# Two 3x3 convolutions with group norm: three-slot rings for the split halves, and 28 instead of 26 steps of y kept on the chip

## The chip, the cores and the metric

The kernel runs on one core of one Trainium2 chip. The metric is the device time of one execution in microseconds (us), as the median of several executions. A core has TensorE (PE in the rows; PEld is its weight load), VectorE (DVE), ScalarE (ACT), GpSimd (POOL) and SyncE (SP); DMAs are issued here by SP and POOL, and in the set-up by ACT, and all share 16 DMA engines.

## The reference

Eight images of 8 channels, 1024 by 1024, in float32. Each of two layers normalises over 4 groups of 2 channels, convolves 3x3 with padding 1, adds a bias, and adds its own input:

```
def _gn(v, G=4, eps=1e-5):
    g = v.reshape(B_, G, C_ // G, H_, W_)
    m = jnp.mean(g, axis=(2, 3, 4), keepdims=True)
    s = jnp.var(g, axis=(2, 3, 4), keepdims=True)
    return ((g - m) / jnp.sqrt(s + eps)).reshape(v.shape)

x = x + _L0_conv_ref(_gn(x), L0_conv_weight, L0_conv_bias)
x = x + _L1_conv_ref(_gn(x), L1_conv_weight, L1_conv_bias)
```

So layer 1 of an image can't begin before the statistics of the whole output y of its layer 0 are known, and layer 0 not before those of the whole x.

## The kernel before

**Tiles and tasks.** An image is cut into T = 64 steps for each layer. One task is one step of one layer of one image: 48 matmuls (64 x 64 weights on 512 columns, lines L459) into one of two PSUM halves of `conv`. There are 8 x 2 x 64 = 1024 tasks. A step t reads the input groups t and t + 1, so each task needs one new group (the first task of a layer two). Layer 0 takes its steps upwards, layer 1 downwards.

**What a task costs each engine.** The new group comes into `x_in` (layer 0, two buffers, from x) or, for layer 1, from `y_cache` (on the chip) or `y_in` (two buffers, from y in HBM). ACT writes its high half in float16 into `split` (L356, `split_high`), DVE the low half (L667, `split_low`); PE convolves; ACT evacuates PSUM (L392) to `y_out` (stored to y by POOL), to `y_cache`, or to `o_out` (stored to out). DVE takes the moments of each new y (L679), and those of the next image's x from separately loaded chunks `x_rows` (L528). POOL first adds the padding into `x_in` (L719), stores, and copies a column of each layer-1 split into `rim` (L733, `take_rim`).

**Order.** `schedule` lists the tasks; every engine runs its own part of that list in order. Image 0's layer 0 runs alone (64 tasks). Then, for b = 1 to 7, layer 1 of image b-1 and layer 0 of image b alternate for 58 pairs (I number a pair p = 0 to 57: layer 1 step 63 - p, layer 0 step p + 6). Behind the pairs comes what I call a **seam**: 6 layer-1 tasks of image b-1 (steps 5 to 0), and, for b < 7, 6 layer-0 tasks of image b+1 (steps 0 to 5). I call the tasks of a seam e, e+1, ... e+11; e-1 is the last task of the pairs. At the end the 64 layer-1 tasks of image 7 run alone. In the pairs of b = 1 to 6 the chunks of image b+1 are loaded too, about 5 for every 4 pairs from p = 3 to 53; for b = 7 there are none.

**Statistics.** Each image and layer needs a chain in which DVE and PE take turns: A aggregates the moments (DVE), "mean" sums over partitions (PE, L420), D the distances (DVE, L563 or L565), "var" (PE, L424), F some 25 small dependent steps that end in `own` (DVE, L601), "bias" (PE, L433), P publishes factors and weights, B the bias (DVE). Each part stands at a fixed place of the list: at a seam, for the next image's layer 0, D stands on DVE behind the low split of task e+2, var on PE behind the matmuls of task e, F on DVE behind the low split of e+3, and bias on PE behind task e+2. Layer 1's chain follows four tasks later. For image 0 both chains (layer 0 of image 1, layer 1 of image 0) stand in the tasks that run alone, and the last one (layer 1 of image 7) in the last seam: 15 chains in all beside the very first.

**Depth.** LOOK = 3: in program order ACT does `evacuate(n)`, then `split_high(n + 3)`; DVE likewise does the moments of n, then `split_low(n + 3)`, then the chain parts placed at n. `split` is one ring for each layer, and before it writes group number `at` ACT waits until the last task that reads the group `at - RING` of that ring is convolved:

```
if at >= RING:
    act.wait_ge(conv_done, done_with(l, at - RING) + 1)
    if l == 1:
        act.wait_ge(rim_taken, at - RING + 1)
```

**The cache.** `y_cache` holds CACHED = 26 steps of y; SEAM = T - CACHED = 38 is the first step that stays on the chip. Steps below it are stored to y and loaded again. RING = 4 is also the number of buffers for the chunks of x.

Of the kernel before, what the change touches and what calls it, by code (L numbers as in the profile page):

```python
# [7 lines left out]
F16 = mybir.dt.float16  # L8
# [15 lines left out]
LOOK = 3  # L24
RING = 4
FIRST_RING = 8
CHUNKS = 64
CACHED = 26
OWN_C, OWN_M, OWN_AM, OWN_W, OWN_R, OWN = 0, 1, 2, 3, 4, 5
# [92 lines left out]
def conv_preact_program(nc, x, x_rows, band, delta, bias, ones, mask, own_mask, pad_mask, out, out_edge):  # L122
# [18 lines left out]
    def place(layer, image, g):  # L141

        return IN_GROUPS * image + (g if layer == 0 else T - g)
# [22 lines left out]
    with ExitStack() as ctx:  # L166
        def sb(name, shape, dt):
            return ctx.enter_context(nc.sbuf_tensor(name, shape, dt))
# [9 lines left out]

        split = [sb(f"split{l}", [P, RING, 2, LANES, PAIRS + 1], F16) for l in range(2)]

# [91 lines left out]
        def half_of(layer, image, g, half):  # L272
            slot = place(layer, image, g) % RING
            return split[layer][:, slot, half, :, layer:PAIRS + 1]
# [56 lines left out]
        def _(act):  # L331
# [6 lines left out]
            def split_high(k):  # L338
                l, b = k.layer, k.image
                for g in new_groups(k):  # L340
                    at = place(l, b, g)
                    if g == new_groups(k)[0] and k.step in (0, T - 1):
                        act.wait_ge(params_ready[l], b + 1)
                    if l == 0:
                        act.wait_ge(padded, at + 1)
                    elif cached(l, g):
                        act.wait_ge(evac_done, number[Task(0, b, g - 1)] + 1)
                    else:
                        n = load_place(b, g)
                        act.wait_ge(y_loaded[n % 2], 16 * transfers(n))  # L350
                    if at >= RING:
                        act.wait_ge(conv_done, done_with(l, at - RING) + 1)
                        if l == 1:
                            act.wait_ge(rim_taken, at - RING + 1)
                    of = 0 if l else b % 2
                    nc.scalar.activation(half_of(l, b, g, 0), source(l, b, g), ACT.Identity,  # L356
                                         scale=factor[l][:, of:of + 1]).then_inc(high_done[l], 1)
# [56 lines left out]
        def _(pe):  # L414
# [24 lines left out]
            def convolve(n, k):  # L439
# [8 lines left out]
                for i, (g, dg) in enumerate(order):  # L448
                    slot = place(l, b, g) % RING
                    for part, (weights, half) in enumerate(((w_high, 0), (w_low, 0), (w_high, 1))):  # L450
# [46 lines left out]
        def _(dve):  # L497
# [106 lines left out]
            def publish(l, b):  # L604
# [14 lines left out]
                else:  # L619
                    link(1, nc.vector.tensor_tensor(pad_y[:, :], own[1][:, OWN_C:OWN_C + 1],  # L620
                                                    own[1][:, OWN_M:OWN_M + 1], ALU.mult))
                    beside = [split[1][:, :, half, :, 0] for half in range(2)]
                    nc.vector.tensor_scalar(beside[0], zeros[:, 0:RING * LANES].rearrange("p (s l) -> p s l", s=RING),
                                            pad_y[:, 0:1], None, ALU.add)
# [3 lines left out]
                    nc.vector.scalar_tensor_tensor(  # L628
                        beside[1], zeros[:, 0:RING * LANES].rearrange("p (s l) -> p s l", s=RING),
                        pad_y[:, 0:1], beside[0], ALU.add, ALU.subtract)  # L630
# [73 lines left out]
        def _(pool):  # L704
# [22 lines left out]
            def take_rim(k):  # L727
                for g in new_groups(k):
                    at = place(1, k.image, g)
                    pool.wait_ge(low_done[1], at + 1)  # L730
                    if g == T and k.image > 0:
                        pool.wait_ge(rim_conv, k.image)
                    nc.gpsimd.tensor_copy(rim[:, :, :, g, 0], split[1][:, at % RING, :, :, PAIRS]  # L733
                                          ).then_inc(rim_taken, 1)
# [141 lines left out]
```

## Time and profile before

| what | value |
|---|---|
| median of 3 runs | 3458.54 us (3448.04 to 3460.95) |
| the profiled execution, its own time | 3448.99 us |
| its span | 3447.2 us |
| mean granted TensorE clock | 0.950 |
| PE / DVE / ACT / POOL busy, share of the span | 84% / 78% / 67% / 24% |
| DMA: moved, mean rate | 1145.68 MB, 332 GB/s |
| DMA queue time as a share of 16 engines' span | 56.7% (SP's queue), 31.2% (POOL's) |

Busy shares are means over stages that differ. The stages here are: image 0 alone (to about 490 us), seven stretches of pairs with six full seams between them, the last seam (from about 3174 us) and the last 64 tasks. A row of the timeline gives a start, a duration, the engine, the line of the kernel and the operation with what it writes and reads; idle time stands in brackets with what ended it. The `y_cache` evacuations of an image begin with its step 38, so they mark places in the list.

### The profile page before, as it was taken

The numbers are of one execution on the slowest core, as the hardware profiler recorded it, in microseconds if no ns is written. First come the engines' busy times: TensorE is split into PE (matmuls) and PEld (weight loads), VectorE is DVE, ScalarE is ACT, GpSimd is POOL, SyncE is SP. The second block draws the span as 40 slices with busy tenths as digits, with TensorE's granted clock in tenths as the row PEclk, the third lists the DMA queues.
The fourth block names the chain that finished last, engine by engine and source line by source line (L and its number), as shares of the span: only waits on it lengthen the run. The fifth ranks groups of instructions, "written<-read, shape, count | busy, mean of one in ns | idle before, by whom it ended". The sixth has DMA issues, their size and how long they took to land.

```text
span 3447.2 us, 111813 instructions
## 1 busy us (share of the span) xinstructions
PE 2884.0 (84%) x50080; PEld 1539.2 (45%) x50080; DVE 2693.5 (78%) x3789; ACT 2311.5 (67%) x2097; POOL 824.7 (24%) x1893
## 2 busy tenths in 40 slices
PE   0356679898998989889898988989898989999886
PEld 0123345454544454444444454445454545555443
DVE  9467979798888878888897878889797987777432
ACT  0134557676777767777676767778576767887665
POOL 0011013222322222222232223222232223322221
PEclk9779989999999999999999999999899999999898
DMA  9479759998899969999899979999799988998386
GB/s 395 148 276 338 250 180 395 406 401 300 330 398 408 386 235 391 403 397 336 291 394 410 391 258 354 402 404 375 245 392 411 402 287 277 335 343 292 148 273 237
DMA packets 315218, 1145.68 MB, mean 332 GB/s; under 512 B 35696, under 2 KB 35952, under 8 KB 314736
## 3 DMA queue, kind: packets, MB, share of 16 engines
q1 hardware_dynamic: 194816, 705.26, 56.7%
q0 software_dynamic: 118912, 432.59, 31.2%
q8 instruction: 391, 6.41, 0.7%
q10 hardware_dynamic: 1008, 0.68, 0.1%
q14 instruction: 91, 0.75, 0.1%
HBM read 705.85 MB, written 432.54 MB: 330 GB/s over the span
## 4 chain that ended last, share of the span: by engine, by line
DMA 39%; DVE 29%; PE 18%; ACT 7%; issue 2%; POOL 1%; SPq 0%; ACTq 0%; DVEq 0%; POOLq 0%
DMA x_in<-x 35%; PE conv L459 18%; DVE split L667 14%; ACT split L356 6%; DVE x_moments L528 6%; DVE y_moments L679 5%; DMA y_in<-y 3%; POOL x_in L719 1%; DMA out<-o_out 1%; DVE mv_x L544 1%; ACT y_out L392 1%; DVE mv_y L548 1%; DMA y<-y_out 1%; ACT y_cache L392 0%; ACT o_out L392 0%
## 5 line engine op out<-in xcount | busy, mean ns | idle before, releaser
L459 PE MATMUL conv<-split,w_high 64*64 64x512 f16 x32768 | 2291.0, 389 | 339.8 <-ACT y_out L392 228.0
L459 PEld LDWEIGHTS conv<-split,w_high 64*64 64x64 f16 x32768 | 998.1, 109 | 1235.4 <-ACT y_out L392 296.6
L459 PE MATMUL conv<-split,w_low 64*64 64x512 f16 x16384 | 1299.8, 387 | 0.0
L667 DVE SCALAR_TENSOR_TENSOR split<-x_in,factor,split 128x1026 f16<-128x1026 f32 x520 | 665.3, 1281 | 460.1 <-ACT split L356 453.7
L356 ACT ACTIVATE split<-x_in,factor 128x1026 f16<-128x1026 f32 x520 | 596.0, 1148 | 604.2 <-POOL x_in L719 596.3
L392 ACT ACTIVATE o_out<-conv,shift,undo 128x1024 f32<-128x1024 f32 x504 | 603.9, 1198 | 194.9 <-PE conv L459 162.2
L459 PEld LDWEIGHTS conv<-split,w_low 64*64 64x64 f16 x16384 | 518.3, 109 | 422.9 <-issue 44.1
L528 DVE BATCH_NORM_STATS2 x_moments<-y_cache 128x6 f32<-128x512 f32 x1024 | 644.1, 679 | 8.4 <-DMA y_cache<-x_rows 7.6
L719 POOL TENSOR_TENSOR x_in<-x_in,pads 128x4 f32<-128x4 f32 x520 | 206.2, 397 | 1517.9 <-DMA x_in<-x 1465.2
L667 DVE SCALAR_TENSOR_TENSOR split<-y_in,factor,split 128x1024 f16<-128x1024 f32 x312 | 396.7, 1272 | 141.4 <-ACT split L356 141.1
L392 ACT ACTIVATE y_out<-conv,shift,undo 128x1024 f32<-128x1024 f32 x304 | 363.0, 1194 | 89.6 <-PE conv L459 61.5
L679 DVE BATCH_NORM_STATS2 y_moments<-y_out 128x6 f32<-128x512 f32 x608 | 389.2, 682 | 41.0 <-ACT y_out L392 40.5
L743 POOL DMA_DIRECT2D out<-o_out x512 | 290.2, 567 | 487.1 <-ACT o_out L392 472.4
L356 ACT ACTIVATE split<-y_in,factor 128x1024 f16<-128x1024 f32 x312 | 355.7, 1140 | 64.3 <-DMA y_in<-y 49.9
L667 DVE SCALAR_TENSOR_TENSOR split<-y_cache,factor,split 128x1024 f16<-128x1024 f32 x208 | 263.3, 1270 | 34.8 <-ACT split L356 34.8
L679 DVE BATCH_NORM_STATS2 y_moments<-y_cache 128x6 f32<-128x512 f32 x416 | 266.0, 681 | 18.1 <-ACT y_cache L392 17.7
L392 ACT ACTIVATE y_cache<-conv,shift,undo 128x1024 f32<-128x1024 f32 x208 | 248.5, 1195 | 43.0 <-PE conv L459 42.9
L746 POOL DMA_DIRECT2D y<-y_out x304 | 164.8, 542 | 452.5 <-ACT y_out L392 439.1
L356 ACT ACTIVATE split<-y_cache,factor 128x1024 f16<-128x1024 f32 x208 | 235.7, 1138 | 13.8 <-DVE w_low L646 13.8
L733 POOL COPY rim<-split 128x4 f16<-128x4 f16 x520 | 137.0, 264 | 87.1 <-DVE split L667 86.9
L420 PE MATMUL stat<-mv_x,ones_sb 128*128 128x4 f32 x16 | 4.5, 350 | 130.7 <-DVE mv_x L544 130.7
L356 ACT ACT_TABLE_LOAD x1 | 1.3, 1283 | 104.7 <-POOL x_in L724 104.7
(67 smaller groups left out, 362.6 us busy)
## 6 DMA issues: line engine op xcount, KB each, us to landing
x_in<-x SPq DMA_DIRECT2D x520, 513.0 KB, 6.8
y_cache<-x_rows SPq DMA_DIRECT2D x512, 512.0 KB, 8.1
out<-o_out POOLq DMA_DIRECT2D x512, 512.0 KB, 6.8
y<-y_out POOLq DMA_DIRECT2D x304, 512.0 KB, 7.1
y_in<-y SPq DMA_DIRECT2D x304, 512.0 KB, 6.7
y_end<-y_cache POOLq DMA_DIRECT2D x8, 512.0 KB, 5.9
y_in<-y_end SPq DMA_DIRECT2D x8, 256.0 KB, 2.9
y_in<-y_end SPq DMA_DIRECT2D x16, 128.0 KB, 4.2
```

What stands on the lines that cost most here:

```text
L356: nc.scalar.activation(half_of(l, b, g, 0), source(l, b, g), ACT.Identity, scale=factor[l][:, of:of + 1]).then_inc(high_done[l], 1)
L392: nc.scalar.activation(to, conv[:, n % 2, :, :], ACT.Identity, scale=undo[l][:, of:of + 1], bias=shift[l][:, of:of + 1]).then_inc(evac_don ...
L459: last = pe.matmul(conv[lane * HALF:(lane + 1) * HALF, n % 2, h, :], weights[l][ks, of, dg, dn, :], split[l][ks, slot, half, lane, dn:dn + ...
L528: last = nc.vector.bn_stats(x_moments[:, at:at + 6], buffer[:, lane, :])
L544: last = nc.vector.bn_aggr(mv_x[:, g, :], x_moments[:, g * size:(g + 1) * size])
L548: link(1, nc.vector.bn_aggr(mv_y[:, :], y_moments[:, :]))
L667: nc.vector.scalar_tensor_tensor(half_of(l, b, g, 1), source(l, b, g), factor[l][:, of:of + 1], half_of(l, b, g, 0), ALU.mult, ALU.subtrac ...
L679: last = nc.vector.bn_stats(y_moments[:, at:at + 6], src)
L719: ins = nc.gpsimd.tensor_tensor(ends, ends, pads[:, b % 2, 4 * variant:4 * variant + 4].rearrange("p (l e) -> p l e", l=LANES), ALU.add)
L733: nc.gpsimd.tensor_copy(rim[:, :, :, g, 0], split[1][:, at % RING, :, :, PAIRS]).then_inc(rim_taken, 1)
L743: pool.dma_start(out[b, t, :, :, :], o_out[:, m % 2, :, :]).then_inc(o_stored[m % 2], 16)
L746: pool.dma_start(y[b, t, :, :].rearrange("p (l n) -> p l n", l=LANES), y_out[:, m % 2, :, :]).then_inc(y_stored[m % 2], 16)
```

## The change

The rings `split` get three slots instead of four (a new constant SPLITS; RING stays 4 for the chunks), and CACHED goes from 26 to 28, so SEAM from 38 to 36. The waits of `split_high` look back three groups instead of four. The order in which the engines take tasks is the same.

```diff
@@ -23,9 +23,10 @@
 HEAD = 6
 LOOK = 3
 RING = 4
+SPLITS = 3
 FIRST_RING = 8
 CHUNKS = 64
-CACHED = 26
+CACHED = 28
@@ -176,7 +177,7 @@
-        split = [sb(f"split{l}", [P, RING, 2, LANES, PAIRS + 1], F16) for l in range(2)]
+        split = [sb(f"split{l}", [P, SPLITS, 2, LANES, PAIRS + 1], F16) for l in range(2)]
@@ -270,7 +271,7 @@
         def half_of(layer, image, g, half):
-            slot = place(layer, image, g) % RING
+            slot = place(layer, image, g) % SPLITS
             return split[layer][:, slot, half, :, layer:PAIRS + 1]
@@ -348,10 +349,10 @@
-                    if at >= RING:
-                        act.wait_ge(conv_done, done_with(l, at - RING) + 1)
+                    if at >= SPLITS:
+                        act.wait_ge(conv_done, done_with(l, at - SPLITS) + 1)
                         if l == 1:
-                            act.wait_ge(rim_taken, at - RING + 1)
+                            act.wait_ge(rim_taken, at - SPLITS + 1)
@@ -446,7 +447,7 @@
-                    slot = place(l, b, g) % RING
+                    slot = place(l, b, g) % SPLITS
...
-                    nc.gpsimd.tensor_copy(rim[:, :, :, g, 0], split[1][:, at % RING, :, :, PAIRS]
+                    nc.gpsimd.tensor_copy(rim[:, :, :, g, 0], split[1][:, at % SPLITS, :, :, PAIRS]
```

The rest of the diff puts SPLITS for RING where DVE fills the padding column of the layer-1 ring.

**First place: SP's loads in the middle of the pairs of image 1.** SP's queue before; `x_rows` are the chunks, `y_in<-y` the loads of stored y:

```order
L299 DMA x_in<-x 128x1026 [waits low_done0]
L310 DMA y_in<-y 128x1024 [waits y_stored1]
L293 DMA y_cache<-x_rows 128x1024 [waits chunk_done]
L299 DMA x_in<-x 128x1026 [waits low_done0]
L310 DMA y_in<-y 128x1024 [waits y_stored0]
L293 DMA y_cache<-x_rows 128x1024 [waits chunk_done]
L299 DMA x_in<-x 128x1026 [waits low_done0]
L310 DMA y_in<-y 128x1024 [waits y_stored1,low_done1]
```

And the same stretch of the changed kernel:

```order
L300 DMA x_in<-x 128x1026 [waits low_done0]
L294 DMA y_cache<-x_rows 128x1024 [waits chunk_done]
L300 DMA x_in<-x 128x1026 [waits low_done0]
L294 DMA y_cache<-x_rows 128x1024 [waits chunk_done]
L300 DMA x_in<-x 128x1026 [waits low_done0]
L311 DMA y_in<-y 128x1024 [waits y_stored1]
```

The first two loads of y are gone, and the first that is left stands two pairs later. POOL loses two stores y<-y_out for each image in the same way: 16 loads and 16 stores less in all.

**Second place: ACT at the first seam.** `split1` is the ring of layer 1, `y_cache` the evacuation of task e-1, and the `o_out` behind it those of e and e+1. Before:

```order
L392 ACTIVATE y_cache<-conv,shift0,undo0 128x1024 [waits chunk_done,y_end_stored,low_done1,conv_done]
L356 ACTIVATE split1<-y_in,factor1 128x2x512 [waits rim_taken,conv_done,y_loaded1]
L392 ACTIVATE o_out<-conv,shift1,undo1 128x1024 [waits o_stored0,conv_done]
L356 ACTIVATE split1<-y_in,factor1 128x2x512 [waits rim_taken,conv_done,y_loaded0]
L392 ACTIVATE o_out<-conv,shift1,undo1 128x1024 [waits o_stored1,conv_done]
```

And of the changed kernel:

```order
L393 ACTIVATE y_cache<-conv,shift0,undo0 128x1024 [waits chunk_done,y_end_stored,low_done1,conv_done]
L357 ACTIVATE split1<-y_in,factor1 128x2x512 [waits rim_taken,conv_done,y_loaded1]
L393 ACTIVATE o_out<-conv,shift1,undo1 128x1024 [waits o_stored0,conv_done]
L357 ACTIVATE split1<-y_in,factor1 128x2x512 [waits rim_taken,conv_done,y_loaded0]
L393 ACTIVATE o_out<-conv,shift1,undo1 128x1024 [waits o_stored1,conv_done]
```

No row moved; only the value of `conv_done` that each split waits for did. The split of task e+2 (first of them) waited for the matmuls of e-2, and now waits for those of e; that of e+3 for those of e and now e+1.

**Third place: DVE at the first seam**, which is the same in both kernels but for the line numbers (here those of before). The split rows are the low halves for tasks e+2 and e+3; L556 to L563 are part D, and from L573 part F:

```order
L667 SCALAR_TENSOR_TENSOR split1<-y_in,factor1,split1 128x2x512 [waits high_done1]
L556 TENSOR_TENSOR diff0<-mv_x,stat0 128x4 [waits mean_summed0]
L561 TENSOR_TENSOR square0<-diff0 128x4 [waits chain0]
L563 TENSOR_TENSOR spread0<-square0,mv_x 128x4 [waits chain0]
L667 SCALAR_TENSOR_TENSOR split1<-y_in,factor1,split1 128x2x512 [waits high_done1]
L573 TENSOR_SCALAR var_eps0<-stat0 128x4 [waits var_summed0]
```

Nothing moved here either: D stands behind the low half of e+2, and F behind that of e+3, in both kernels.

## Rows read from the trace of the kernel before

**Rows 1.** Page, DMA issues: KB each, median us from issue to landing.
```profile
y<-y_out POOLq DMA_DIRECT2D x304, 512.0 KB, 7.1
y_in<-y SPq DMA_DIRECT2D x304, 512.0 KB, 6.7
```

**Rows 2.** Windows: us, busy us (count) per engine, PEclk, DMA share, GB/s.
```profile
545.00:613.00 68.00, 62.20 (x1140) 32.38 (x1136) 60.29 (x78) 51.72 (x49) 21.09 (x48) 1.00 1.02 397
613.00:690.00 77.00, 65.56 (x1144) 32.84 (x1140) 61.27 (x78) 52.79 (x49) 19.91 (x48) 0.95 1.02 405
...
2930.00:3160.00 230.00, 230.00 (x4260) 126.67 (x4256) 167.10 (x178) 200.63 (x178) 67.33 (x155) 1.00 0.92 331
```

**Rows 3.** Timeline of ACT, image 1 beside image 0: start us, us, operation.
```profile
546.75 1.19 ACT L392 ACTIVATE y_out<-conv,shift,undo 128x1024 f32<-128x1024 f32 x1
...
615.11 1.19 ACT L392 ACTIVATE y_out<-conv,shift,undo 128x1024 f32<-128x1024 f32 x1
...
695.00 1.20 ACT L392 ACTIVATE y_cache<-conv,shift,undo 128x1024 f32<-128x1024 f32 x1 [2.27 <-PE conv L459]
```

**Rows 4.** Timeline of ACT, image 3 beside image 2.
```profile
1336.53 1.19 ACT L392 ACTIVATE y_out<-conv,shift,undo 128x1024 f32<-128x1024 f32 x1
...
1405.17 1.19 ACT L392 ACTIVATE y_out<-conv,shift,undo 128x1024 f32<-128x1024 f32 x1
...
1482.85 1.19 ACT L392 ACTIVATE y_cache<-conv,shift,undo 128x1024 f32<-128x1024 f32 x1
```

**Rows 5.** Timeline, all engines, first seam; idle before and its releaser in brackets.
```profile
833.35 1.15 ACT L356 ACTIVATE split<-y_in,factor 128x1024 f16<-128x1024 f32 x1 [1.14 <-DMA y_in<-y]
...
835.60 0.59 PE L420 MATMUL stat<-mv_x,ones_sb 128*128 128x4 f32 x2 [4.64 <-DVE mv_x L544]
...
836.60 1.27 DVE L667 SCALAR_TENSOR_TENSOR split<-y_in,factor,split 128x1024 f16<-128x1024 f32 x1
...
838.17 0.16 DVE L563 TENSOR_TENSOR spread<-square,mv_x 128x4 f32<-128x4 f32 x1
...
840.16 0.39 PE L424 MATMUL stat<-spread,ones_sb 128*128 128x4 f32 x2
840.29 1.20 ACT L392 ACTIVATE o_out<-conv,shift,undo 128x1024 f32<-128x1024 f32 x1 [5.79 <-PE conv L459]
...
842.57 1.28 DVE L667 SCALAR_TENSOR_TENSOR split<-y_in,factor,split 128x1024 f16<-128x1024 f32 x1 [4.24 <-ACT split L356]
...
843.32 1.20 ACT L392 ACTIVATE o_out<-conv,shift,undo 128x1024 f32<-128x1024 f32 x1 [0.79 <-PE conv L459]
...
848.86 0.17 DVE L601 TENSOR_REDUCE own<-kept 128x5 f32<-128x20 f32 x1
...
849.09 1.14 PE L433 MATMUL stat<-own,band_sb 64*64 64x1 f32 x13 [3.23 <-DVE own L601]
...
849.09 1.15 ACT L356 ACTIVATE split<-y_in,factor 128x1024 f16<-128x1024 f32 x1 [1.97 <-DMA y_in<-y_end]
...
855.77 1.21 ACT L392 ACTIVATE o_out<-conv,shift,undo 128x1024 f32<-128x1024 f32 x1 [5.53 <-PE conv L459]
```

**Rows 6.** Windows, 10 us of the first seam, columns as in Rows 2.
```profile
850.00:860.00 10.00, 8.83 (x105) 5.22 (x104) 9.17 (x10) 4.21 (x5) 2.97 (x6) 0.70 0.43 170
```

**Rows 7.** Timeline of ACT, first steps of image 2.
```profile
870.21 1.20 ACT L392 ACTIVATE y_out<-conv,shift,undo 128x1024 f32<-128x1024 f32 x1 [0.67 <-issue]
871.31 1.14 ACT L356 ACTIVATE split<-x_in,factor 128x1026 f16<-128x1026 f32 x1
874.97 1.21 ACT L392 ACTIVATE y_out<-conv,shift,undo 128x1024 f32<-128x1024 f32 x1 [2.52 <-PE conv L459]
```

**Rows 8.** Line L433 (PE): idle us before it, and times (both PE queues).
```profile
  DVE own L601: 99.9, 32
```

**Rows 9.** Windows, last phase: splits from y_cache, then from y_in.
```profile
3230.00:3300.00 70.00, 64.93 (x1180) 33.95 (x1176) 30.82 (x24) 53.42 (x49) 19.47 (x50) 1.00 0.55 206
3320.00:3430.00 110.00, 85.47 (x1420) 41.19 (x1412) 38.53 (x30) 68.80 (x61) 22.30 (x60) 0.95 0.85 281
```

More of the change, by code:

```diff
@@ L622, in publish @@
                     beside = [split[1][:, :, half, :, 0] for half in range(2)]
-                    nc.vector.tensor_scalar(beside[0], zeros[:, 0:RING * LANES].rearrange("p (s l) -> p s l", s=RING),
+                    nc.vector.tensor_scalar(beside[0], zeros[:, 0:SPLITS * LANES].rearrange("p (s l) -> p s l", s=SPLITS),
                                             pad_y[:, 0:1], None, ALU.add)
@@ L628, in publish @@
                     nc.vector.scalar_tensor_tensor(
-                        beside[1], zeros[:, 0:RING * LANES].rearrange("p (s l) -> p s l", s=RING),
+                        beside[1], zeros[:, 0:SPLITS * LANES].rearrange("p (s l) -> p s l", s=SPLITS),
                         pad_y[:, 0:1], beside[0], ALU.add, ALU.subtract)
```

## The prediction

> **What bounds the kernel now.** I read the stretches first, because the busy shares of the page mix them. In the pairs of b = 1 to 6 the DMA engines are busy without a break at about 400 GB/s [rows 2]; TensorE is idle for 6 and 11 us of these windows. In the pairs of b = 7, which load no chunks, it is the other way round: DMA share 0.92 and PE busy for all 230 us; 4260 matmuls at 96 a pair are 44.4 pairs, so 5.18 us a pair or 2.59 us a task [rows 2]. Second, I read what one pair costs as its traffic changes. In image 1 the twelve pairs from step 14 to step 26 take 68.4 us (615.11 - 546.75), the twelve from step 26 to 38 take 79.9 us; in image 3 it is 68.6 and 77.7 us [rows 3, 4]. The second dozen is where stores of y and loads of y overlap. Third, the seam: there PE waits for DVE's statistics, with 4.64 us idle ahead of "mean" and 3.23 us ahead of "bias" [rows 5], and all 16 chains together have 99.9 us of such waits ahead of "bias", both PE queues added [rows 8]. The chain of statistics, not the data, sets the time of a seam.
>
> **What the bigger cache takes off.** Each of the 32 transfers is 512 KB [rows 1].
> - Pairs of b = 1 to 6: two stores and two loads less for each, 24 in all. Stores go on to p = 31 and loads begin at p = 25, issued up to one and a half pairs ahead, so the second dozen holds about 8.5 more transfers than the first. 79.9 - 68.4 = 11.5 us is 1.35 us each, 77.7 - 68.6 = 9.1 us is 1.07 us each; 0.524 MB at the 405 GB/s of that window is 1.29 us [rows 2 to 4]. I take 1.2: 24 x 1.2 = **29 us**, ends 26 and 32.
> - Pairs of b = 7: PE-bound [rows 2], so the two stores and two loads there are worth 0.
> - Image 0's two stores: 0 to 2.6, I take 1.5. The last phase has two tasks fed from the cache instead of y_in: 1180 matmuls in 70 us are 2.85 us a task, 1420 in 110 us are 3.72 [rows 9], so 2 x 0.87, about 2; ends 0 and 2.
>
> Together 32.5 us off, ends 26 and 37.
>
> The Trainium skill (DMA: Bandwidth & Descriptors, Where 436 GB/s comes from) says that traffic between HBM and SBUF is held to about 358 GB/s per core. The rows do not agree, with 397 to 405 GB/s. By the page's figure an estimate for the 24 transfers would be 24 x 1.46 = 35 us, which changes no case below.
>
> **What the narrower ring costs.** The new wait is nearly always the matmuls of the task of the same layer two places back.
> - Where the layers alternate, that is task n-1 as ACT comes to the split of n+3, and ACT has just evacuated n, so it costs 0 in all 406 pairs, however slow DMA is.
> - Where one layer runs alone, it is task n+1. Then ACT can split n+3 only when n+1 is convolved, and evacuates n+1 after that. The loop is matmuls 2.59 + split 1.15 + evacuation 1.20 [rows 2, 5] = 4.94 us for two tasks, 2.47 a task: under PE's own 2.59. As a plain throughput limit it binds nowhere, but it takes away the lead.
>
> That lead is used at the statistics. I follow the first seam [rows 5].
> 1. The high split of e+2 ran at 833.35, while PE sat in "mean"; its low half ran at 836.60 and D ended at 838.33, before the matmuls of e did (840.2). So "var" at 840.16 waited for nothing. Now the high split waits for the matmuls of e: 1.15 + 1.28 + 0.5 for D (836.60 + 1.27 to 838.33) and the hand-offs give **3.05 us** in which PE stands at "var". The evacuation of e queues behind this split on ACT, but the next matmuls stand behind "var" anyway. POOL's rim copy and SP's next load of y wait for the low half; the load, 6.7 us [rows 1], still lands before its split is allowed.
> 2. The clock. After 4.64 us idle the matmuls of e took 4.1 us (836.2 to 840.29); after 3.23 us idle those of e+3 took at most 5.5 us (849.09 + 1.14 to 855.77), and that window shows a mean granted clock of 0.70, a mix of 2.4 and 1.2 GHz [rows 5, 6]. Against 2.59 that is 1.5 us, and the whole doubling. The new 3.05 us gap may bring the same to e+1: between 0 and 2.6, and I take **1.3**.
> 3. F starts behind the low half of e+3. Before: own ready at 849.03, which is 5.75 us after the matmuls of e+1 ended (843.28). Now the high split itself starts there: 1.15 + 1.28 + 5.2 for F (843.85 to 849.03) = 7.6. "Bias" is **1.85 us** later still.
>
> So 6.2 us for a chain, ends 4.9 and 7.5. The same positions hold for the layer-0 chains of the six full seams, both chains behind image 0, and the last chain: nine. 9 x 6.2 = **56 us**, ends 44 and 68.
>
> The six layer-1 chains of full seams stand behind splits of a new image, which wait for tasks long done. But the high split of e+5 ran at 849.09 and must now wait for the matmuls of e+3 (855.7); then come an evacuation and two splits before D: I put 0.8 us, ends 0 and 1.2. In the first steps of image 2 the split at 871.31 must wait for the matmuls that end at 874.95 [rows 7]: its x slot is free 3.6 us later, and most of this hides behind the publishing of layer 1's weights; 1.0 us, ends 0 and 2.9. 6 x 1.8 = **11 us**, ends 0 and 25.
>
> The rest: the same first steps behind image 0 (1), the start of the last phase, which splits four groups ahead and has three slots (1), the first tasks of all (1), and 3 us for jitter in the last 64 tasks, where the two-task loop has little to spare: **6 us**, ends 0 and 13.
>
> **Sum.** 56 + 11 + 6 = 73 us on, 32.5 off: +40 us, with ends +7 (44 - 37) and +80 (106 - 26). Against the profiled execution's own 3449.0 us (1.8 above its span) that is 3489. This execution lies near the fastest of the three runs shown, 9.5 below their median, so for the median I forecast 3458.5 + 40, about 3498.
>
> **Rivals.**
> - *The wait is covered (ends faster).* If PE's stalls at the seams were set by something that the split does not feed, only the saved transfers would count: 32.5 off and some 10 on, 3436. It needs the nine chains to lose less than (32.5 - 17 - 6) / 9, about 1 us each. For it: low halves elsewhere run far ahead. Against it: rows 5 show D and F right behind those low halves in DVE's own order, and 3.05 us is a sum of durations. Chance 0.06.
> - *A wash.* The bare waits without a clock penalty and without the second chains: 44 on plus some 5, 32.5 to 37 off, +7 to +17: about 3470. Chance 0.13.
> - *Forecast*, +17 to +60. Chance 0.62.
> - *Heavier.* Either each new gap costs the clock in full and the first steps of each image delay their x loads into the DMA-bound pairs (9 x 1.3 + 6 x 1.9 more, +63), or the saved transfers do not pay, because the pairs with one stream less are held by the round trip of the two x_in buffers (32.5 not gained, +73; against it, that the pairs with more transfers are slower by the price of those transfers, rows 3 and 4). Chance 0.19.
>
> **Chances and range.** Within 0.5%, 17 us, a measurement of this kernel can hardly tell a change from none. Slower: 0.62 + 0.19 and a little of the wash, 0.83; same 0.11; faster 0.06. The range from 3472 to 3526 leaves out the covered case, about half of the wash and a third of the heavier one.
>
> **What the new profile would show.** The rows at each seam: "mean" still 4.6 us idle; "var" with some 3 us idle where it had none, released by the distances; "bias" with 5 us instead of 3.2; ACT's splits released by PE's matmuls. Six seams about 8 us longer each, the tasks behind image 0 some 13, the last seam some 7. The dozen pairs from step 26 to 38 some 4 to 5 us shorter in images 1 to 6, and 62 us for a dozen as before in image 7. HBM traffic down by 16.8 MB. I am wrong if the split of e+2 does not wait for PE, if the dozens don't shorten, or if ordinary pairs lengthen.

## The result, and the profile after

The changed kernel is slower: 3505.88 us median (3500.14 to 3512.5, 4 runs) against 3453.29 us for the kernel before on the same chip, a ratio of 1.0153 with a 95% interval of 1.0117 to 1.0188. On another chip, later, it was 1.0197 (1.0164 to 1.0230). Two single executions, slow at a low granted clock, are left out of all medians and ratios below: one of this later measurement (11198 us, clock 0.262) and one of e11 (3946 us, clock 0.743). I had forecast 3498 us, 40 more than the median before; it was 53 more. The profiled execution took 3511.1 us with a span of 3509.3 us and a mean granted clock of 0.944. The bytes that the DMAs moved fell as they should, from 1145.68 to 1128.90 MB.

To see where the time went I cut both spans at the evacuations that ACT does for the same tasks (start of one to start of the other; the first and the last edge is that of the span):

| stretch | before | changed | difference | forecast |
|---|---|---|---|---|
| start to step 55 of image 0 | 416.6 | 413.7 | -2.9 | -1 |
| from there to step 6 of image 1 (two chains) | 82.5 | 95.9 | +13.4 | +13.4 |
| pairs of b = 1 to 6, six together | 2001.0 | 1973.0 | -28.0 | -29 |
| six full seams, together | 377.3 | 442.4 | +65.0 | +48 |
| pairs of b = 7 | 296.3 | 296.0 | -0.3 | 0 |
| last seam | 48.7 | 59.0 | +10.3 | +7 |
| last 64 tasks | 224.7 | 229.3 | +4.6 | +1 |

The rows give +62 in all, the medians +53: single executions of one kernel here differ by some 10 us, and the profiled one was near the fastest before and near the slowest of the changed kernel. So the stretches are good to a few us each; the six seams of the changed kernel lie between 72.0 and 77.8 us, those before between 61.5 and 63.9.

The first seam, on all engines (start, duration, engine and line, operation, idle time before it and what ended it), beside [rows 5]:

```profile
842.12 0.59 PE L421 MATMUL stat<-mv_x,ones_sb 128*128 128x4 f32 x2 [4.64 <-DVE mv_x L545]
...
846.85 1.15 ACT L357 ACTIVATE split<-y_in,factor 128x1024 f16<-128x1024 f32 x1 [8.11 <-PE conv L460]
...
848.03 1.28 DVE L668 SCALAR_TENSOR_TENSOR split<-y_in,factor,split 128x1024 f16<-128x1024 f32 x1 [4.82 <-ACT split L357]
...
849.61 0.16 DVE L564 TENSOR_TENSOR spread<-square,mv_x 128x4 f32<-128x4 f32 x1
...
849.83 0.59 PE L425 MATMUL stat<-spread,ones_sb 128*128 128x4 f32 x2 [3.09 <-DVE spread L564]
...
855.79 1.15 ACT L357 ACTIVATE split<-y_in,factor 128x1024 f16<-128x1024 f32 x1 [6.70 <-issue]
...
856.97 1.28 DVE L668 SCALAR_TENSOR_TENSOR split<-y_in,factor,split 128x1024 f16<-128x1024 f32 x1 [7.20 <-ACT split L357]
...
863.34 0.17 DVE L602 TENSOR_REDUCE own<-kept 128x5 f32<-128x20 f32 x1
...
863.57 1.15 PE L434 MATMUL stat<-own,band_sb 64*64 64x1 f32 x13 [5.27 <-DVE own L602]
...
869.97 1.15 ACT L357 ACTIVATE split<-y_in,factor 128x1024 f16<-128x1024 f32 x1 [9.33 <-PE conv L460]
```

The high split of e+2 (846.85) now waits 8.11 us and is released by PE, where it ran while PE waited. Its low half follows at 848.03, D ends at 849.77, and "var" stands idle for 3.09 us where it had no wait. The matmuls of e+1 then take from 850.35 to 855.7, 5.3 us. Only then comes the high split of e+3, F ends at 863.51, and "bias" waits 5.27 us instead of 3.23. The split of e+5 waits 9.33 us for PE, and now stands on the way to the second chain. Over the whole run the waits ahead of "bias" grew from 99.9 us [rows 8]:

```profile
  DVE own L602: 130.0, 28
```

and the waits of ACT's splits for PE (us, times), before and of the changed kernel, were

```profile
  PE conv L459: 1.4, 1
...
  PE conv L460: 166.1, 35
```

Of these 35 waits only two, of 1.36 us each, stand within the pairs. Another 83.4 us in 21 waits, none before, are put down to "issue", like the one at 855.79, and two of them stand within the pairs, 1.9 us each.

Windows of the changed kernel (us, busy us and counts of PE, PEld, DVE, ACT and POOL, granted clock, DMA share, GB/s): ten us of that seam, the matmuls of e+1 alone, those at image 0's first chain, then the two dozens of pairs of image 1 that [rows 2] showed:

```profile
850.00:860.00 10.00, 8.29 (x98) 3.79 (x98) 2.75 (x11) 3.84 (x4) 0.86 (x3) 0.72 0.42 119
850.40:855.70 5.30, 5.30 (x53) 2.30 (x56) 0.00 (x0) 0.00 (x0) 0.00 (x0) 0.51 0.62 191
435.30:439.70 4.40, 4.40 (x53) 2.14 (x56) 0.80 (x2) 0.00 (x0) 0.20 (x1) 0.61 0.37 123
556.00:625.00 69.00, 63.72 (x1140) 33.28 (x1136) 60.82 (x77) 53.54 (x49) 21.38 (x50) 0.98 1.01 388
625.00:700.00 75.00, 64.35 (x1148) 33.09 (x1144) 62.24 (x81) 53.06 (x50) 19.67 (x46) 0.98 1.02 410
```

and ACT's evacuations that bound these dozens, beside [rows 3]:

```profile
556.61 1.19 ACT L393 ACTIVATE y_out<-conv,shift,undo 128x1024 f32<-128x1024 f32 x1
...
625.12 1.19 ACT L393 ACTIVATE y_out<-conv,shift,undo 128x1024 f32<-128x1024 f32 x1
...
699.90 1.20 ACT L393 ACTIVATE y_cache<-conv,shift,undo 128x1024 f32<-128x1024 f32 x1 [1.17 <-PE conv L460]
```

The granted clock of 0.72 over 850 to 860 is a mix of the two levels: over the matmuls of e+1 it is 0.51, the lower level, 1.2 GHz. At image 0's first chain it is 0.61, so there the level rose before e+1 was done, and its matmuls took 4.5 us. The pairs are DMA-bound as before, 1.01 to 1.02 busy, but the second dozen takes 74.8 us instead of 79.9; in all six images it is 74.0 to 75.9 instead of 77.4 to 79.9, 3.6 us less in the mean, while the first dozen is 66.7 to 68.9 us, from 68.2 to 69.1.

The first steps of image 2 on ACT, beside [rows 7]:

```profile
886.89 1.15 ACT L357 ACTIVATE split<-x_in,factor 128x1026 f16<-128x1026 f32 x1 [1.71 <-PE conv L460]
887.95 1.19 ACT L393 ACTIVATE y_out<-conv,shift,undo 128x1024 f32<-128x1024 f32 x1
890.61 1.15 ACT L357 ACTIVATE split<-x_in,factor 128x1026 f16<-128x1026 f32 x1 [1.48 <-PE conv L460]
891.67 1.19 ACT L393 ACTIVATE y_out<-conv,shift,undo 128x1024 f32<-128x1024 f32 x1
```

Before, the split at 871.31 waited for nothing and was done 2.5 us ahead of the next evacuation (874.97). Now each split waits for PE, and the next evacuation starts right behind it.

### The profile page after: what moved, and what is told of

It is laid out like the page before. It is cut to its first block, busy times and chain, and to the rows that moved or that the text cites. A ratio compares the mean times of both kernels' runs of the same rounds, so it can differ in the third digit from the quotient of the medians.

```text
span 3509.3 us, 111765 instructions
## 1 busy us (share of the span) xinstructions
PE 2895.2 (83%) x50080; PEld 1526.8 (44%) x50080; DVE 2693.9 (77%) x3789; ACT 2305.7 (66%) x2097; POOL 789.0 (22%) x1877
## 2 busy tenths in 40 slices
DMA packets 310610, 1128.90 MB, mean 322 GB/s; under 512 B 35184, under 2 KB 35440, under 8 KB 310128
## 4 chain that ended last, share of the span: by engine, by line
DMA 37%; DVE 31%; PE 17%; ACT 7%; issue 4%; POOL 1%; SPq 0%; ACTq 0%; DVEq 0%; POOLq 0%
DMA x_in<-x 31%; PE conv L460 17%; DVE split L668 15%; DVE x_moments L529 8%; ACT split L357 6%; DVE y_moments L680 5%; DMA out<-o_out 3%; DMA y_in<-y 2%; DMA y<-y_out 2%; POOL x_in L720 1%; ACT o_out L393 1%; DVE mv_x L545 1%; ACT y_out L393 0%; PE stat L434 0%; ACT y_cache L393 0%
## 5 line engine op out<-in xcount | busy, mean ns | idle before, releaser
L460 PEld LDWEIGHTS conv<-split,w_high 64*64 64x64 f16 x32768 | 983.6, 109 | 1254.4 <-ACT y_out L393 267.7
L668 DVE SCALAR_TENSOR_TENSOR split<-y_in,factor,split 128x1024 f16<-128x1024 f32 x296 | 376.8, 1273 | 194.8 <-ACT split L357 194.4
L357 ACT ACTIVATE split<-y_in,factor 128x1024 f16<-128x1024 f32 x296 | 337.8, 1141 | 225.4 <-PE conv L460 86.0
L680 DVE BATCH_NORM_STATS2 y_moments<-y_out 128x6 f32<-128x512 f32 x576 | 368.9, 682 | 17.7 <-ACT y_out L393 17.3
L393 ACT ACTIVATE y_out<-conv,shift,undo 128x1024 f32<-128x1024 f32 x288 | 343.4, 1193 | 39.4 <-PE conv L460 22.8
L668 DVE SCALAR_TENSOR_TENSOR split<-y_cache,factor,split 128x1024 f16<-128x1024 f32 x224 | 283.9, 1271 | 42.6 <-ACT split L357 42.6
L680 DVE BATCH_NORM_STATS2 y_moments<-y_cache 128x6 f32<-128x512 f32 x448 | 286.4, 681 | 9.1 <-ACT y_cache L393 8.8
L393 ACT ACTIVATE y_cache<-conv,shift,undo 128x1024 f32<-128x1024 f32 x224 | 267.1, 1193 | 23.0 <-PE conv L460 22.8
L357 ACT ACTIVATE split<-y_cache,factor 128x1024 f16<-128x1024 f32 x224 | 254.1, 1138 | 24.1 <-DVE w_low L647 11.3
L434 PE MATMUL stat<-own,band_sb 64*64 64x1 f32 x384 | 25.7, 224 | 61.8 <-DVE own L602 61.8
```

Source lines behind the costliest of these rows:

```text
L393: nc.scalar.activation(to, conv[:, n % 2, :, :], ACT.Identity, scale=undo[l][:, of:of + 1], bias=shift[l][:, of:of + 1]).then_inc(evac_don ...
L434: last = pe.matmul(stat[l][lane * HALF:(lane + 1) * HALF, 8 + col:9 + col], band_sb[0:HALF, of, n // 2, n % 2, :], own[l][0:HALF, OWN_AM:O ...
L460: last = pe.matmul(conv[lane * HALF:(lane + 1) * HALF, n % 2, h, :], weights[l][ks, of, dg, dn, :], split[l][ks, slot, half, lane, dn:dn + ...
L668: nc.vector.scalar_tensor_tensor(half_of(l, b, g, 1), source(l, b, g), factor[l][:, of:of + 1], half_of(l, b, g, 0), ALU.mult, ALU.subtrac ...
L680: last = nc.vector.bn_stats(y_moments[:, at:at + 6], src)
```

## The experiments

The ratio is that to the kernel before on the same chip (the changed kernel's row is its first measurement). The chips differ from row to row by up to 0.3%, so rows are best compared by their ratios. "Seam" is the mean over the six full seams of the profiled execution.

| kernel | median us | ratio (95% interval) | image 0's chains | six pairs stretches, mean | seam | last seam |
|---|---|---|---|---|---|---|
| before | 3453.3 | 1 | 82.5 | 333.5 | 62.9 | 48.7 |
| changed | 3505.9 | 1.0153 (1.0117 to 1.0188) | 95.9 | 328.8 | 73.7 | 59.0 |
| e1: three slots, 26 steps | 3548.4 | 1.0281 (1.0257 to 1.0304) | 96.7 | 331.4 | 75.4 | 57.6 |
| e2: four slots, 28 steps | 3427.5 | 0.9922 (0.9897 to 0.9947) | 82.5 | 328.1 | 63.5 | 48.3 |
| e3: changed, D and F ahead | 3459.1 | 1.0020 (1.0006 to 1.0035) | 84.2 | 330.5 | 68.8 | 49.0 |
| e4: before, D and F ahead | 3452.2 | 1.0001 (0.9987 to 1.0015) | 80.8 | 332.6 | 64.0 | 44.5 |
| e5: changed, gap filled | 3495.4 | 1.0118 (1.0100 to 1.0136) | 91.3 | 329.8 | 71.4 | 55.1 |
| e6: layer 0 four, layer 1 three | 3504.1 | 1.0137 (1.0116 to 1.0158) | 82.0 | 329.1 | 73.8 | 58.8 |
| e7: layer 0 three, layer 1 four | 3457.9 | 1.0006 (0.9991 to 1.0021) | 95.7 | 328.5 | 66.5 | 49.4 |
| e8: four slots, 30 steps | 3397.9 | 0.9842 (0.9822 to 0.9863) | 81.9 | 324.3 | 63.4 | 49.4 |
| e9: e8 with D, F and A ahead | 3390.6 | 0.9840 (0.9812 to 0.9867) | 81.0 | 323.1 | 65.1 | 44.8 |
| e11: changed, D, F and A ahead | 3476.9 | 1.0093 (1.0065 to 1.0121) | 84.7 | 328.9 | 71.6 | 49.4 |
| e12: e8 with parts of the chains moved | 3375.5 | 0.9794 (0.9770 to 0.9819) | 79.4 | 321.5 | 62.1 | 45.6 |

### The two halves of the change, apart: e1 and e2

```diff
 SPLITS = 3
-CACHED = 28
+CACHED = 26
```

> Only the ring is narrowed to three slots; the cache stays at 26 steps. Theory (the ring costs at the statistics of the seams, and the saved transfers pay about 1.2 us each on their own): 3453 + 53 + 30, so about 3536 us, 2.4% over before, and the profile shows the same 3.1 us ahead of var and 5.2 us ahead of bias as the changed kernel. Rival (the bigger cache does not pay; the ring alone costs 53): about 3506 us.

It came out at 1.0281, some 95 us over before, against 83 forecast. PE at its first seam:

```profile
856.64 0.39 PE L425 MATMUL stat<-spread,ones_sb 128*128 128x4 f32 x2 [3.08 <-DVE spread L564]
...
869.31 1.14 PE L434 MATMUL stat<-own,band_sb 64*64 64x1 f32 x13 [5.28 <-DVE own L602]
```

The same 3.08 and 5.28 us as with both edits. For e2 the kernel before got `CACHED = 28` and nothing else:

```diff
 RING = 4
-CACHED = 26
+CACHED = 28
```

> Only the cache is enlarged to 28 steps; the ring keeps four slots. Theory: 24 saved transfers of the DMA-bound pairs at 1.2 us and 2 to 4 us elsewhere, so 3453 - 31, about 3422 us, 0.9% under before; the dozen pairs from step 26 to 38 some 4 us shorter, seams as before. Rival (the pairs were shorter in the changed kernel only because its seams left the DMA queues emptier): 3450 us, no change.

0.9922, 27 us under before (25.8 by the medians), against 31. PE at its first seam:

```profile
832.23 0.59 PE L424 MATMUL stat<-spread,ones_sb 128*128 128x4 f32 x2
...
841.15 0.71 PE L433 MATMUL stat<-own,band_sb 64*64 64x1 f32 x13 [3.02 <-DVE own L601]
...
848.39 0.39 PE L420 MATMUL stat<-means,ones_sb 128*128 128x4 f32 x2 [2.20 <-DVE means L549]
```

"Var" waits for nothing, "bias" 3.02 us, as before. So the edits are independent as far as these intervals tell, their costs close to additive (0.9922 x 1.0281 = 1.0201, against 1.0153 and 1.0197 measured for both), and the rival by which the bigger cache pays nothing is out. e2 also shows that the freed slots weren't needed to hold 28 steps: with four slots these fit as well.

### Is it D and F behind the waiting splits? e3 and e4

In nine chains D and F moved ahead of the low split of their task, in the changed kernel (e3) and in the one before (e4); the layer-1 chains of full seams stayed as they were:

```diff
-            put(late, end - 1, ("D", 0, b + 1))
+            put(early, end - 1, ("D", 0, b + 1))
...
-            put(late, end, ("F", 0, b + 1), ("P", 0, b + 1))
+            put(early, end, ("F", 0, b + 1))
+            put(late, end, ("P", 0, b + 1))
```

> The changed kernel (three slots, 28 steps) with one difference in DVE's order: in the nine chains that were hit, parts D and F stand ahead of the low split of their task instead of behind it. Theory (the cost is that D and F queue behind splits that now wait for PE): var no longer waits and its cold matmuls go, bias waits under 1 us; each of the nine chains gets back its 7.8 us and some 3 us that the kernel before lost too, so 3506 - 9 x 10, about 3415 us. Rival (three slots cost because splits come late as such, wherever the statistics stand): about 3500 us.

It gave back 47 us of the 91 expected: more than the rival's 6, about half of the theory's. PE at the first seam of e3:

```profile
833.13 0.39 PE L428 MATMUL stat<-spread,ones_sb 128*128 128x4 f32 x2
...
841.10 0.71 PE L437 MATMUL stat<-own,band_sb 64*64 64x1 f32 x13 [2.26 <-DVE own L605]
...
849.36 0.59 PE L424 MATMUL stat<-means,ones_sb 128*128 128x4 f32 x2 [3.07 <-DVE means L553]
...
858.38 0.39 PE L428 MATMUL stat<-spread,ones_sb 128*128 128x4 f32 x2 [4.42 <-DVE spread L569]
```

The wait of "var" is gone, the cold matmuls of e+1 with it, and "bias" stands 17.8 us behind the last evacuation of the pairs instead of 26.0. It still waits 2.26 us, since F ahead of the low split of e+3 is still behind that of e+2, which waits for PE. But the second "mean" now waits 3.07 us and the second "var" 4.42, which they did for 0.85 and 2.67 us in the changed kernel. A seam got 4.9 us shorter, not 10. ACT's row of the split of e+5 shows a second thing that the new order does:

```profile
850.12 1.15 ACT L360 ACTIVATE split<-y_in,factor 128x1024 f16<-128x1024 f32 x1 [7.42 <-DMA y_in<-y_end]
```

SP issues the load of `y_end` only when the low split of e+3 is done, and that split now stands behind F. Over the run ACT's splits waited 36.9 us for `y_end` in e3, and 13.2 us in the kernel before (1.4 in the changed kernel, where PE released them later than the load). Where no second chain follows at once, nearly all came back: image 0's two chains 84.2 us, from 95.9 (82.5 before), the last seam 49.0, from 59.0 (48.7 before).

> The kernel before (four slots, 26 steps) with the same change of DVE's order. Theory: F starts when var is done, about 3 us earlier than before, so each of nine chains gives 3 us: 3453 - 27, about 3426 us. Rival (before, F was held by var and by the matmuls, not by the low split ahead of it): 3453 us. Against the changed kernel with the same order this one shows what three slots still cost once D and F stand ahead: the theory expects under 25 us, the rival the full 83.

Its ratio is 1.0001: nothing. The profile shows why:

```profile
842.03 0.59 PE L427 MATMUL stat<-spread,ones_sb 128*128 128x4 f32 x2
...
847.97 0.71 PE L436 MATMUL stat<-own,band_sb 64*64 64x1 f32 x13
...
856.24 0.49 PE L423 MATMUL stat<-means,ones_sb 128*128 128x4 f32 x2 [4.76 <-DVE means L552]
...
864.12 0.59 PE L427 MATMUL stat<-spread,ones_sb 128*128 128x4 f32 x2 [3.15 <-DVE spread L568]
```

"Bias" came without a wait and 2.7 us sooner in the mean of the seams (1.3 in the first), about as expected. The second "mean" then waited 4.76 us in every seam, instead of 0.4 to 3.6, and "var" 3.15 us here, and a seam was 64.0 us, from 62.9. The waits of ACT's splits for `y_end` rose to 39.2 us. So my price for the order alone was wrong: the gain at "bias" is real, and is given back some 8 us later.

The expectation also asked what three slots still cost in this order. Set beside e4 and the 27 us of the cache, e3 says 33 us, where the theory had under 25 and the rival the full 83. D and F behind the splits are thus more than half of the ring's cost, and not all of it.

### The clock: e5

```diff
+            def keep_busy(rims):
+                if rims > 0:
+                    pe.wait_ge(rim_ready, rims)
+                for _ in range(12):
+                    for h, lane in TILES:
+                        ks = slice(h * HALF, (h + 1) * HALF)
+                        pe.matmul(rim_sum[lane * HALF:(lane + 1) * HALF, h, :],
+                                  delta_sb[ks, 0, 0, 0, :],
+                                  delta_sb[ks, 0:2, :, :, :].rearrange("p v a b n -> p (v a b n)"),
+                                  start=True, stop=True)
...
                 elif part == "var":
+                    if l == 0 and b > 0 or l == 1 and b in (0, B - 1):
+                        keep_busy(b - 2 if l == 0 else B - 2 if b else 0)
```

> The changed kernel with 48 matmuls of 512 columns on constants, into a PSUM tile that nobody reads then, put between the matmuls of e and the wait of var in the nine chains that were hit; they fill most of the 3.1 us gap with work. Theory (the gap costs twice: once itself, once by the granted clock after it, 5.3 us instead of 2.6 for the matmuls of e+1): each chain gives back up to 2.6 us, 3506 - 23, about 3483 us, and var still waits until the same distance from the matmuls of e. Rival (the matmuls of e+1 are slow for another reason, or the clock is set by the 4.6 us gap ahead of mean): 3506 us.

PE at its first seam, and a window over the matmuls of e+1 (columns as above):

```profile
846.62 2.75 PE L424 MATMUL rim_sum<-delta_sb 64*64 64x512 f16 x48
849.87 0.38 PE L438 MATMUL stat<-spread,ones_sb 128*128 128x4 f32 x2 [0.50 <-DVE spread L577]
...
860.86 1.14 PE L447 MATMUL stat<-own,band_sb 64*64 64x1 f32 x13 [5.29 <-DVE own L615]
```

```profile
850.00:855.00 5.00, 5.00 (x94) 2.79 (x98) 0.74 (x1) 1.92 (x2) 0.17 (x1) 1.00 0.74 210
```

The 48 extra matmuls fill 2.75 us of the gap, "var" is no earlier (849.87, against 849.83 without them), and the matmuls of e+1 run at a granted clock of 1.00 from 850.2 to 855.6 together with those of e+2. "Bias" follows "var" after 11.0 us instead of 13.7. Over the nine chains this stretch got shorter by 2.8 us in four and by 1.5 to 1.7 in five, 2.1 in the mean; that is what the clock took at each. By stretch the kernel gained 4.6 us at image 0, 3.9 in the last seam and 2.3 in each full seam, 22 in all; the profiled execution was 20 us shorter (3491.0 against 3511.1). The medians say 10.5, the ratios 0.35% to 0.8%, 12 to 27 us; the interval of e5 overlaps that of the changed kernel's first measurement and not that of its second, so the size rests on the traces. The added matmuls compute nothing that is used: all that they return is what the lower clock had cost.

### Which ring: e6 and e7

```diff
+SLOTS = (4, 3)
...
-            slot = place(layer, image, g) % RING
+            slot = place(layer, image, g) % SLOTS[layer]
```

> Cache of 28 steps, ring of layer 0 with four slots, ring of layer 1 with three. Theory: the seams' first chains stand in layer-1 tasks, so they pay as in the changed kernel (six seams at some 9 us, the last seam 10), and image 0's two chains do not: 3427 + 65, about 3492 us. Rival (the cost is spread over both rings alike): 3427 + 39, about 3467 us.

> Cache of 28 steps, ring of layer 0 with three slots, ring of layer 1 with four. Theory: image 0's two chains pay (13 us) and the first steps of each new image (six times 1.7): 3427 + 23, about 3450 us. Rival (spread over both alike): about 3467 us. If the two rings' costs add up to much less than the 79 us of both, the waits shield one another.

Against e2, which has four slots in both, e6 costs 0.0215, 74 us, and e7 0.0084, 29 us. Image 0's chains stand in layer-0 tasks and the seams' first chains in layer-1 tasks, and the stretches follow that: e6 has 82.0 at image 0 and 73.8 in a seam, e7 has 95.7 and 66.5. PE of e7 at image 0's first chain, and then at its first seam:

```profile
438.35 0.49 PE L425 MATMUL stat<-spread,ones_sb 128*128 128x4 f32 x2 [3.10 <-DVE spread L564]
...
450.89 1.14 PE L434 MATMUL stat<-own,band_sb 64*64 64x1 f32 x13 [5.22 <-DVE own L602]
```

```profile
852.09 0.38 PE L425 MATMUL stat<-spread,ones_sb 128*128 128x4 f32 x2
...
861.01 0.71 PE L434 MATMUL stat<-own,band_sb 64*64 64x1 f32 x13 [3.22 <-DVE own L602]
```

3.10 and 5.22 us in the one, none and 3.22 in the other. The two seam costs do not add up: layer 0's ring alone costs 3.0 us a seam (63.5 to 66.5, with single seams from 62.9 to 70.2), but nothing on top of layer 1's (73.8 against 73.7). The traces place e7's loss behind the second "bias": from there to step 6 of the new image it takes 26.5 us in the mean against 23.3 in e2, while the chains themselves take as long as in e2; with three slots for layer 1 this piece is 24.5 us in e6 and 24.7 in the changed kernel. So the loss lies in the first steps of the new image. That these have slack once the second chain is late, and so hide it, is argued and not shown.

### A better kernel: e8, e9, e11 and e12

e8 is the kernel before with `CACHED = 30`.

> Four slots in both rings and a cache of 30 steps: stores of y end two pairs earlier and loads begin two later again, so stores and loads no longer share a pair. Theory: 24 more transfers gone from DMA-bound pairs at 1.1 to 1.2 us each: 3427 - 27, about 3400 us, under both kernels. Rival (the pairs that are left with one stream less are held by the round trip of the two x buffers or by PE at 5.2 us a pair): 3415 to 3427 us.

0.9842, by the ratios 55 us under before and 28 under e2. ACT's evacuations that bound its dozens of image 1:

```profile
542.21 1.18 ACT L392 ACTIVATE y_out<-conv,shift,undo 128x1024 f32<-128x1024 f32 x1
...
610.56 1.19 ACT L392 ACTIVATE y_out<-conv,shift,undo 128x1024 f32<-128x1024 f32 x1
...
679.30 1.19 ACT L392 ACTIVATE y_cache<-conv,shift,undo 128x1024 f32<-128x1024 f32 x1
```

68.4 and 68.7 us: with stores and loads of y in different pairs the second dozen costs what the first does.

e9 adds to e8 the order of e3 and moves part A of the second chain ahead, into DVE's wait for e; e11 is the same order in the changed kernel:

```diff
-            put(late, end + 1, ("A", 1, b))
+            put(late, end - 1, ("A", 1, b))
```

> Four slots, cache of 30 steps, D and F of the nine chains ahead of their low splits, and in the six full seams part A of layer 1's chain moved three tasks ahead, into the 4.2 us in which DVE waits for e anyway. Theory (with D and F ahead alone, the 2.9 us gained at bias came back as 4.8 us ahead of the second mean, because A, 3.6 us long, stood behind P and a low split): the second mean stops waiting, each seam gets some 4 us shorter than in the kernel with 30 steps, image 0's chains 2 and the last 4: 3398 - 30, about 3368 us. Rival (the second chain is held by its splits, not by A): about 3392 us.

3390.6 us, ratio 0.9840 (0.9812 to 0.9867): no faster than e8. PE and then ACT at its first seam:

```profile
838.66 0.71 PE L436 MATMUL stat<-own,band_sb 64*64 64x1 f32 x13 [0.52 <-DVE own L604]
...
842.10 0.39 PE L423 MATMUL stat<-means,ones_sb 128*128 128x4 f32 x2
...
854.95 0.59 PE L427 MATMUL stat<-spread,ones_sb 128*128 128x4 f32 x2 [9.74 <-DVE spread L568]
```

```profile
846.46 1.15 ACT L359 ACTIVATE split<-y_in,factor 128x1024 f16<-128x1024 f32 x1 [7.06 <-DMA y_in<-y_end]
```

The second "mean" doesn't wait at all and "var" waits 9.74 us. ACT's split of e+5 waited 7.06 us for `y_end`. SP issues that load only when the low split of e+3 is done, and F now runs ahead of that split. Over the run ACT's splits waited 45.4 us for `y_end`. The seams took 65.1 us.

> The changed kernel (three slots, 28 steps) with the order of the last run's DVE. Theory: with three slots the high split of e+5 and the low splits behind it wait for the matmuls of e+3, so the second chain stays held by splits: it gains over the 3459 us of D and F ahead alone only the wait of the second mean, 3 to 4.8 us for each of six seams, less what its var then waits: about 3445 us. Rival (the order makes up for the ring entirely): 3368 + 26, about 3395 us.

1.0093 (1.0065 to 1.0121), worse than e3 by 0.7% and 32 us over my forecast. "Bias" waited 5.97 us at the first seam instead of 2.26, the seams took 71.6 instead of 68.8. DVE's rows of the first seam show why:

```profile
833.40 1.28 DVE L671 SCALAR_TENSOR_TENSOR split<-y_in,factor,split 128x1024 f16<-128x1024 f32 x1 [4.89 <-ACT split L360]
834.61 3.61 DVE L552 BATCH_NORM_AGGREGATE mv_y<-y_moments 128x2 f32<-128x768 f32 x1
...
838.39 0.16 DVE L577 TENSOR_SCALAR var_eps<-stat 128x4 f32<-128x4 f32 x1
```

A was to fill DVE's wait for e. With three slots that wait lies ahead of the low split of e+2, and A behind it. So the 3.61 us of A come between that split and F, which in e3 began right behind it, and "bias" is later by as much (3.7 us). The waits of ACT's splits for `y_end` were 59.7 us, the most of all runs.

> Four slots, cache of 30 steps; in the six full seams only part A of layer 1's chain moves ahead, into DVE's wait for e, and D and F of layer 0's chain stand behind their low splits as before; image 0's two chains and the last one keep D and F ahead. Theory (in the last best kernel the seams did not shorten because F ahead of the low split of e+3 delays the load of y_end for e+5, which waits for that low split): with F back behind it the load is as early as before, the second mean no longer waits 1.9 us, and each seam is 2 to 3 us shorter than the 63.4 us of the kernel with 30 steps; image 0 2 and the last seam 4 less: ratio to before 0.984 - 0.006, about 0.978. Rival (the seam is held by the x loads of the new image, whatever the chains do): seams 63 us, ratio 0.983.

3375.5 us, ratio 0.9794 (0.9770 to 0.9819), the fastest kernel of this study. It is e8 with A ahead in the full seams, D and F behind their low splits there, and D and F ahead at image 0 and in the last seam. PE at its first seam:

```profile
834.49 0.80 PE L435 MATMUL stat<-own,band_sb 64*64 64x1 f32 x13 [3.22 <-DVE own L603]
...
839.58 0.39 PE L422 MATMUL stat<-means,ones_sb 128*128 128x4 f32 x2
...
845.10 0.53 PE L426 MATMUL stat<-spread,ones_sb 128*128 128x4 f32 x2 [2.41 <-DVE spread L567]
```

The second "mean" no longer waits, "var" waits 2.41 us. A seam is 62.1 us, 1.3 under e8 and not 2 to 3; image 0's chains and the last seam gained 2.5 and 3.8. The waits for `y_end` were back to 11.9 us, which fits the reading of e9. These stretches make 14 us, and the ratio fell by 0.0048, 17 us. The profiled execution was the fastest of its six; the 17 us by which its six stretches of pairs were shorter than e8's have no cause that I can show.

Last, the changed kernel was timed once more beside e9 and e11:

> The changed kernel once more, on the chip of these runs, to set the run with the gap filled beside it: 3506 us; with the gap filled it was 3495.

Its median is 3517.6 us, the ratio 1.0197 (1.0164 to 1.0230).

## Why the prediction was right, and where its sizes were off

- **The saved transfers: right.** 29 us forecast for the pairs of b = 1 to 6, 28.0 in the trace, and 27 by e2's ratio. The second dozen got shorter by 3.6 us in the mean (1.8 to 5.1), a little less than the 4 to 5 said. Nothing in the pairs of b = 7, as forecast. Per removed transfer it is 28.0 / 24 = 1.17 us, between the two dozens' 1.07 and 1.35. The estimate by the Trainium skill (DMA: Bandwidth & Descriptors, Where 436 GB/s comes from: about 358 GB/s), 35 us, would have been too high; rows after show 388 and 410 GB/s.
- **No cost in ordinary pairs: right.** The pairs of b = 7, where PE is the bound and every wait would show, took 296.0 us against 296.3. In e1, the ring alone, the six stretches of DMA-bound pairs took 331.4 us in the mean against 333.5.
- **The wait at "var": right in place and size.** 3.05 us forecast, 3.09 in each of the six full seams and 3.10 to 3.24 in the other three chains. e7 shows it follows the ring of the layer whose tasks the chain stands in.
- **The wait at "bias": right.** 5.0 to 5.3 us in eight chains against 5.1 (3.23 + 1.85); in the last chain 7.97, from 5.82.
- **The clock: the term that was mis-sized.** The prediction took 1.3 us a chain, the middle of 0 and 2.6. I read it as what the way from "var" to "bias" grew by, less what the wait at "bias" grew by: 1.5 to 3.0 us, 2.1 in the mean, 19 us over the nine chains and not 12. e5, which keeps PE at work in the gap, got the same 19 us back there. The matmuls of e+1, 2.8 us before, took 5.3 in four chains and 4.1 to 4.5 in five. These 7 us are a third of the 22 by which the traces exceed the forecast (the medians exceed it by 13). With them a chain of a full seam costs 7.8 us ("bias" 18.6 us behind the last pair before, 26.4 now, means of six seams) and not 6.2: 3.1 at "var", 2.4 for the clock, 2.0 at "bias" and 0.3 at "mean". The Trainium skill (TensorE: Matmul & The Clock Gate, Part 1: The HAM clock gate) says that the gate was seen to pass half of the clock's pulses or all of them, and no share between. The rows agree: 0.51 over the 5.3 us of e+1 in the first seam, 1.00 in e5, and 0.61 over 4.4 us at image 0, where the level rose on the way. A size between the ends is thus a matter of when the level rises. Taking the middle was a guess, and it was too low.
- **The second chains and the first steps: too small.** 0.8 and 1.0 us forecast; from "bias" to "bias" a seam lost 1.4 more, and behind it 1.7, together 8 us more than forecast for six seams. In the last seam, 10.3 us for a forecast of 7, "mean" waited 9.34 us instead of 7.17; why is open.
- **The last 64 tasks.** +3 for jitter less 2 for the cache gave +1; the rows show +4.6. In e2, with the cache alone, the stretch was unchanged (224.8), so the 2 us weren't there. The six traces with three slots for layer 1 have 224.4 to 235.9 us, 231.4 in the mean, the seven with four slots 220.8 to 230.4, mean 225.3. The two overlap, so a cost of the ring here is likely but not shown.
- **The sum.** The terms that came out too small (clock, second chains and first steps, last seam, last tasks) make the 22 us of the traces. No term came out much too large, so none hid these: the time is within the range by the range's width, and not because errors cancelled.
- **The step behind it, that D and F queue behind splits that now wait for PE:** shown by e3 for the first chains (bias 8.2 us sooner, the wait at "var" gone, image 0 and the last seam back to within 2 us of before). In full seams e3 returned only 4.9 of 10.8 us, because the wait moved on to the second chain, and the load of `y_end` came later by the same edit; e4 and e9 show the same handing on, and in e12, where F stands behind again, the late load is gone. That e3 would return 10 us a chain was my error after the result, not the prediction's.

## What to carry to other kernels

Count what a slot of a ring does at the places where the pipeline stops, not only in its steady loop: here the fourth slot was worth nothing in 406 pairs and some 80 to 95 us in all, because statistics on an in-order engine stand behind splits that need it. A serial chain that two engines pass to and fro should not queue behind work that is released by the very engine that waits for the chain; and when one of its waits goes, look at the next one, and at which load was waiting for the instruction that moved back. Before giving up a buffer for space, see whether the space is there anyway.

## What the runs showed of the hardware that I had not expected

- A gap of 3.1 us on PE, behind one of 4.6 us and one task of 4.1 us, was followed by a whole task at the lower level, 5.3 us, in the first seam; with 2.75 us of matmuls on constants in the gap the granted clock over 850 to 855 was 1.00. e5 returned 20 us of 3511 so, 0.6%. The same page of the Trainium skill puts the ramp to the full clock below 1% of a typical kernel's span; here the nine gaps alone came to 0.6%, and they are not the only tasks at the lower level, as the 0.70 of [rows 6] shows.
- Loads and stores between HBM and the chip ran at 388 to 410 GB/s together for whole dozens of pairs.
